# Order of the expert tiles, the wait of their loads, and the place of the weight split in a one-core adaLN block

## The chip, the cores and the metric

The kernel runs on one core of a Trainium2 chip. The metric is the device time of a launch in microseconds (us), lower is better. TensorE is written PE, VectorE DVE, ScalarE ACT, GpSimd POOL and SyncE SP, as in the profile.

## The reference, cut to what matters

```python
mod = (silu(c) @ wmod).reshape(32, 6, 1, 128)
sa, ca, ga, sb, cb, gb = mod[:, 0] ... mod[:, 5]      # ga, gb kept away from zero
h = layernorm(x) * (1 + ca) + sa                      # x: 32 x 256 x 128
x = x + ga * memory_attention(h)                      # 32x32 state, a scan over 256 time steps
h = layernorm(x) * (1 + cb) + sb
x = x + gb * moe(h)

def moe(h):                                           # 8 experts, each token uses 2
    p = softmax(h @ Wg + bg);  w, idx = top_k(p, 2);  w = w / sum(w)
    y = sum over the two: w * (gelu(h @ W1[e] + b1[e]) @ W2[e] + b2[e])   # 128 -> 512 -> 128
```

There are 8192 tokens, so 16384 pairs of a token and an expert.

## The kernel before, in words

The 8192 tokens are 64 chunks of 128, taken in 16 **groups** of 4 chunks (`NG = 16`, `BC = 4`). The kernel has three stages.

**Attention steps.** The loop `for w in range(NG + 2)` stands once in the program of each engine. Step w does the attention of group w, the second layer norm of group w−1 and the expert choice of group w−2, and the order within a step is written out by hand on each engine. DVE finds the two best experts of each token (`best_two`), makes one-hots, adds them to `T` (`taken`) and sums them to running counts (`counted`). PE makes the rank of each pair within its expert (`ranks`), and DVE the row number `pos` (`placed`, L730). POOL then writes the group's token rows to `routed` in HBM, eight indirect scatters of 128 rows for each group (L389). A row holds the 128 values and, as its 129th element, where its result belongs. The rows pass through a ring of `RB = 4` buffers; ACT may fill one again (`second_norm`) when the scatters out of it have landed (`rows_out`). In `routed` each expert has its own region.

**The table.** After the last step PE sums the counts (`cnt_ps`), DVE works out how many tiles of 256 rows each expert has, and for each of the 71 tiles its expert and first row (L850 to L868). SP and ACT write a block of padding rows behind each expert's last row (`put_pads`). ACT and DVE split the weights of the eight experts, W1 and W2, into a high and a low part: the high one is a rounding copy on ACT (L499, L505), the low one a subtraction on DVE (L878, L885), 16 pieces of 128x512 each.

**The expert loop.** 71 tiles, expert by expert. SP loads tile n from `routed` into slot n mod 8 (`SLOTS = 8`, `load_tile`). Each engine's program takes tile n through its stations: PE transposes it (L1129), multiplies by W1 in three products (L1141 to L1143) one tile later, by W2 (L1154, L1158) two tiles later and transposes back three tiles later (L1167); ACT does the Gelu (L554), the rounding copy (L559), the bias (L565) and the output copy (L572); DVE copies the tile's weights (L917, L900) and subtracts for the low part of the hidden values (L907, `gl = g − gh`, two inputs in SBUF). POOL scatters the tile's 256 results to `y_rows` with two indirect scatters (`put_y`, L398), with row numbers that stand in the tile's own load slot. So the slot is free for tile n+8 only when these scatters have landed (`tile_out`), and a results buffer (`YSLOTS = 4`) after four tiles. `put_y` stands behind the loop of the routed scatters in POOL's program.

What holds SP's first tile load:

```python
sp.wait_ge(S["table_ready"], 2)
sp.wait_ge(S["pads_in"], 16 * (NE + 1))
for s in range(RB):
    sp.wait_ge(rows_out[s], rows_sent(s, NG))     # all 128 scatters
```

**The tail.** When all results are scattered, SP loads them back in token order (L361), ACT and DVE weight them, POOL adds them to x (L407) and SP stores.

Of the kernel before, what the change touches and what calls it, by code (L numbers as in the profile page):

```python
# [44 lines left out]
SKIP = 1 << 20  # L45
DECAY = 0.99
# [70 lines left out]
def build(nc, x, Wq, Wk, Wv, Wo, gate, M0, Wg, bg, W1, b1, W2, b2, c, wmod,  # L117
          c_square, c_small, c_dest, out, routed, y_rows):
    with ExitStack() as ctx:
# [46 lines left out]
        hT = sb("hT", [P, BC * P])  # L166
        qT = sb("qT", [MEM, 2, BC * P])
        kS = sb("kS", [P, 2, BC, MEM])
# [7 lines left out]
        h2T = sb("h2T", [P, BC * P])  # L176
# [3 lines left out]
        T = sb("T", [P, 2, BC + 1, NE], BF16)  # L180
# [6 lines left out]
        cnt_i = sb("cnt_i", [P, NE], I32)  # L187
        tiles_f = sb("tiles_f", [P, 3, NE])
        beyond = sb("beyond", [P, 2, NE])
# [4 lines left out]
        tin = rows[:].rearrange("p r k c w -> p (r k c) w")[:, 0:2 * SLOTS, :]  # L194
        tin = tin.rearrange("p (s h) w -> p s h w", h=2)
# [6 lines left out]
        g = stage[:, 0].rearrange("p (b f) -> p b f", b=2)  # L202
        gh = sb("gh", [P, 2, FB * TR], F32R)
# [56 lines left out]
        def norm_columns(n):  # L260


            return slice(0 if has(n) else BC, 2 * BC if has(n - LAG) else BC)

# [27 lines left out]
        def _(sp):  # L292
# [36 lines left out]
            put_pads(sp, range(0, NE // 2))  # L329
# [3 lines left out]
            sp.wait_ge(S["pads_in"], 16 * (NE + 1))  # L333
            for s in range(RB):
                sp.wait_ge(rows_out[s], rows_sent(s, NG))

            def load_tile(j):
                at_least(sp, S["th_ps"], j.n - SLOTS + 1)
                settle(sp)

                at_least(sp, tile_out[j.place % YSLOTS], y_left(j, SLOTS))
                settle(sp)
                row = sp.value_load(tile_row[0:1, bass.ds(j.n, 1)], min_val=0, max_val=PAD_ROW)
# [66 lines left out]
        def _(act):  # L410
# [24 lines left out]
            def transposed(g):  # L435
                act.wait_ge(S["hT_ps"], g + 1)
                at_least(act, S["v_ps"], g)
                act.activation(hT[:], bank[0][:], ACT.Copy).then_inc(S["hT_ready"], 1)
# [22 lines left out]
            def transposed2(p):  # L461
                act.wait_ge(S["h2T_ps"], p + 1)
                at_least(act, S["lg_ps"], p)
                act.activation(h2T[:], bank[5][:], ACT.Copy).then_inc(S["h2T_ready"], 1)
# [30 lines left out]
            def split_w1(i):  # L495

                act.wait_ge(S[f"w1_in{i}"], 16)
                for e in range(i * NE // 2, (i + 1) * NE // 2):
                    act.activation(W1hl[:, e, 0], W1hl[:, e, 1].bitcast(F32), ACT.Copy).then_inc(S["split_hi"], 1)  # L499

            def split_w2(i):
                act.wait_ge(S[f"w2_in{i}"], 16)
                for e in range(i * NE // 2, (i + 1) * NE // 2):
# [7 lines left out]
            for w in range(NG + 2):  # L511
# [3 lines left out]
                if has(l):  # L515
                    transposed2(l)
                if has(w):
# [26 lines left out]
            put_pads(act, range(NE // 2, NE))  # L544
# [48 lines left out]
        def _(dve):  # L593
# [99 lines left out]
            def taken(l, c):  # L693
                after(c)
                dve.tensor_tensor(T[:, l % 2, 0:BC, :], oh[:, 0], oh[:, 1], ALU.add).then_inc(S["t_ready"], 1)

            def counted(l):
                b = l % 2
                dve.wait_ge(S["t_ready"], l + 1)
                at_least(dve, S["cum_ready"], l)  # L700
                with nc.allow_low_precision(reason="counts of at most one per chunk, up to 64: exact"):
                    dve.tensor_reduce(T[:, 1 - b, BC, :], T[:, b].rearrange("p c e -> p e c"), AX_X,
                                      ALU.add).then_inc(S["cum_ready"], 1)

# [91 lines left out]
            for w in range(NG + 2):  # L796
# [51 lines left out]
            cnt = bank[7][:, 0:NE]  # L848
            dve.wait_ge(S["zeroed"], 3)
            dve.tensor_tensor(padpos[:], cnt, expert_base, ALU.add).then_inc(S["pads_ready"], 1)  # L850
            then(dve.tensor_scalar(cnt_i[:], cnt, float(TR - 1), None, ALU.add))

            tiles, upto, jump = tiles_f[:, 0, :], tiles_f[:, 1, :], tiles_f[:, 2, :]
# [337 lines left out]
```

## Time and profile before

| | us |
|---|---|
| median of 3 runs | 519.61 (518.8 to 520.64) |
| the profiled execution: its time, and the span of the trace | 522.14, 519.9 |
| PE, DVE, ACT, POOL busy | 406.6, 415.1, 397.0, 303.3 |
| attention steps, first to last | about 12 to 194 |
| first tile load | 226.4 |
| loads of y | from 479.3 |

All starts below are microseconds from the start of the span. A timeline row has the start, the duration, the engine, the line, the operation, what it writes and reads, how many instructions are merged in the row, and in brackets how long the engine was idle before it and what ended that. A POOL row of an indirect scatter shows the time that POOL itself needs, not the landing of the data. PEclk is the clock that was granted to TensorE, as a share of 2.4 GHz.

### The profile page before, as it was taken

How to read it: one execution, taken by the hardware profiler on the slowest of the kernel's cores; microseconds unless marked ns; L12 is line 12 of the kernel's file. 1: busy time of each engine (PE TensorE's matmuls, PEld its weight loads, DVE VectorE, ACT ScalarE, POOL GpSimd, SP SyncE). 2: the span in 40 equal slices, each digit the busy share in tenths (PEclk: the TensorE clock that was granted, in tenths of full speed). 3: DMA queues.
4: the chain of work that ended last, by engine and by line, in shares of the span. 5: the costliest groups of instructions: out<-in, count | busy, mean ns of one | idle time of the engine just before them, and what ended most of it. 6: DMA issues, size and time to landing. Idle time of an engine off the chain costs nothing.

```text
span 519.9 us, 11448 instructions
## 1 busy us (share of the span) xinstructions
PE 406.6 (78%) x3127; PEld 363.3 (70%) x3127; DVE 415.1 (80%) x1343; ACT 397.0 (76%) x956; POOL 303.3 (58%) x294
## 2 busy tenths in 40 slices
PE   3699999999999730029999999999999999991000
PEld 2367777777777620029999999999999999991000
DVE  5548988988988847227999999999999999980694
ACT  3358788788787664008999999999999999991761
POOL 0000777777777777721555565565666656886474
PEclk9969999999999955559999999999999999997555
DMA  4964111111111114131222223322222222210998
GB/s 125 320 156 118 49 53 49 47 54 49 48 53 48 55 52 135 52 83 28 73 85 80 80 82 83 85 79 77 77 76 70 79 76 77 78 45 26 390 347 231
DMA packets 56169, 50.32 MB, mean 97 GB/s; under 512 B 8441, under 2 KB 45733, under 8 KB 56112
## 3 DMA queue, kind: packets, MB, share of 16 engines
q1 hardware_dynamic: 45616, 31.68, 21.9%
q0 software_dynamic: 8640, 17.06, 9.7%
q10 hardware_dynamic: 1856, 0.90, 0.7%
q8 instruction: 25, 0.41, 0.4%
q14 instruction: 32, 0.26, 0.2%
HBM read 27.16 MB, written 23.37 MB: 97 GB/s over the span
## 4 chain that ended last, share of the span: by engine, by line
PE 39%; ACT 20%; issue 15%; POOL 14%; DVE 7%; DMA 2%; ACTq 0%; POOLq 0%; DVEq 0%; SPq 0%
POOL routed L389 13%; ACT stage L554 12%; PE bank L1154 5%; ACT att L565 4%; DVE bank L938 3%; PE bank L1158 3%; PE bank L1005 3%; PE kv L1021 3%; PE bank L1065 2%; PE bank L1045 2%; PE bank L1056 2%; ACT hn L572 2%; PE bank L981 2%; PE kv L1141 2%; PE kv L1143 2%
## 5 line engine op out<-in xcount | busy, mean ns | idle before, releaser
L398 POOL DMA_INDIRECT y_rows<-hn,rows x142 | 147.6, 1039 | 106.3 <-ACT hn L572 83.3
L389 POOL DMA_INDIRECT routed<-rows,pos x128 | 134.6, 1051 | 88.1 <-DVE pos L730 49.4
L907 DVE TENSOR_TENSOR gl<-stage,gh 128x1024 fp32r<-128x1024 f32 x71 | 86.6, 1219 | 4.4 <-ACT gh L559 4.3
L554 ACT ACTIVATE stage<-kv,bs 128x256 f32<-128x256 f32 x144 | 56.6, 475 | 34.3 <-PE kv L1143 33.8
L1154 PE MATMUL bank<-gh,W2s 128*128 128x256 f32 x568 | 79.8, 282 | 1.3 <-ACT hn L572 1.2
L559 ACT ACTIVATE gh<-stage 128x1024 fp32r<-128x1024 f32 x71 | 75.4, 1061 | 2.2
L1154 PEld LDWEIGHTS bank<-gh,W2s 128*128 128x128 f32 x568 | 73.0, 189 | 1.6 <-issue 1.6
L900 DVE CAST W2s<-W2hl 128x1024 fp32r x71 | 49.3, 694 | 9.5 <-PE bank L1158 0.5
L554 ACT ACTIVATE stage<-bank,bs 128x256 f32<-128x256 f32 x140 | 54.9, 476 | 0.6
L1129 PE MATMUL bank<-square,rows 128*128 128x128 f32 x142 | 27.9, 279 | 32.4 <-DMA rows<-routed 32.4
L917 DVE CAST W1s<-W1hl 128x1024 fp32r x71 | 48.6, 685 | 0.6 <-issue 0.6
L1141 PE MATMUL kv<-th,W1s 128*128 128x256 f32 x144 | 44.4, 308 | 1.6 <-DVE bs L924 1.6
L1158 PE MATMUL bank<-gl,W2s 128*128 128x256 f32 x284 | 45.6, 282 | 0.0
L914 DVE CAST th<-bank 128x256 fp32r<-128x256 f32 x71 | 29.7, 419 | 18.9 <-PE bank L1129 18.9
L1141 PE MATMUL bank<-th,W1s 128*128 128x256 f32 x140 | 42.8, 306 | 0.0
L1143 PE MATMUL kv<-th,W1s 128*128 128x256 f32 x144 | 41.2, 286 | 0.0
L1129 PEld LDWEIGHTS bank<-square,rows 128*128 128x128 f32 x142 | 17.9, 143 | 33.1 <-issue 32.3
L1142 PE MATMUL kv<-tl,W1s 128*128 128x256 f32 x144 | 41.0, 285 | 0.0
L1143 PE MATMUL bank<-th,W1s 128*128 128x256 f32 x140 | 39.6, 283 | 0.0
L1142 PE MATMUL bank<-tl,W1s 128*128 128x256 f32 x140 | 39.4, 282 | 0.0
L1158 PEld LDWEIGHTS bank<-gl,W2s 128*128 128x128 f32 x284 | 38.9, 188 | 0.2 <-DVE gl L907 0.2
L565 ACT ACTIVATE att<-bank,bs 128x256 f32<-128x256 f32 x71 | 32.5, 457 | 1.9 <-PE bank L1158 1.9
(177 smaller groups left out, 1036.3 us busy)
## 6 DMA issues: line engine op xcount, KB each, us to landing
rows<-routed SPq DMA_DIRECT2D x71, 132.0 KB
X<-in_L_attn_x SPq DMA_DIRECT2D x64, 64.0 KB, 2.2
rows<-y_rows SPq DMA_DIRECT2D x8, 512.0 KB, 7.1
stage<-y_rows SPq DMA_DIRECT2D x8, 512.0 KB, 7.2
out<-X SPq DMA_DIRECT2D x12, 256.0 KB, 6.5
y_rows<-hn,rows POOLq DMA_INDIRECT x142
W1hl<-in_L_ffn_W SPq DMA_DIRECT2D x2, 1024.0 KB, 6.7
routed<-rows,pos POOLq DMA_INDIRECT x128, 2.3
```

Source lines behind the costliest of these rows:

```text
L389: pool.indirect_dma_start(routed, bass.IndirectOffsetOnAxis(pos[:, n % RB, k * BC + j:k * BC + j + 1], 0), rows[:, n % RB, k, j, :], None) ...
L398: pool.indirect_dma_start(y_rows, bass.IndirectOffsetOnAxis(tin[:, j.place, h, D:D + 1].bitcast(I32), 0), ysb[:, j.place % YSLOTS, h, :], ...
L554: act.activation(g[:, b, f * TR:(f + 1) * TR], bank[2 + 2 * b + f // 2][:, f % 2 * TR:(f % 2 + 1) * TR], ACT.Gelu, bias=bs[:, j.place % 4, ...
L559: act.activation(gh[:, b, :], g[:, b, :], ACT.Copy).then_inc(S["gh_ready"], 1)
L565: act.activation(yT[:, b, :], bank[6 + b][:, 0:TR], ACT.Identity, bias=bs[:, j.place % 4, FB:FB + 1]).then_inc(S["yT_ready"], 1)
L900: dve.tensor_copy(W2s[:, b], W2hl[:, bass.ds(expert.pop(j.n) * FB, FB), :]).then_inc(S["w2_copied"], 1)
L907: dve.tensor_tensor(gl[:, b, :], g[:, b, :], gh[:, b, :].bitcast(F32), ALU.subtract).then_inc(S["gl_ready"], 1)
L1141: pe.matmul(hid, w1h, th[:, b, :], start=True, stop=False)
L1142: pe.matmul(hid, w1h, tl[:, b, :], start=False, stop=False)
L1143: pe.matmul(hid, w1l, th[:, b, :], start=False, stop=True).then_inc(S["mm1"], 1)
L1154: pe.matmul(y, W2s[:, b, f, i * D:(i + 1) * D], gh[:, b, f * TR:(f + 1) * TR], start=(f == 0 and i == 0), stop=False)
L1158: ins = pe.matmul(y, W2s[:, b, f, 0:D], gl[:, b, f * TR:(f + 1) * TR], start=False, stop=(f == FB - 1))
```

## The change

Four things change. First, the table orders the tiles not by expert but by the group that completes them: for each of 17 stages (after each of the 16 groups, and at the end the partly filled tiles) and each expert, it counts the whole tiles up to there. Of the first g groups' pairs at least `4·g − 7` tiles of 256 rows are whole, whatever the choice of experts was. Second, SP's load of tile n waits only for the scatters of as many groups as that bound needs (`whole_after`). The paddings move to SP, one ahead of each of the loads 8 to 15, and are waited for at tile 53. SP's loop over tiles is written out. Third, the split of the weights moves from behind the attention steps into them, two pieces in the steps 2 and 3 and one in each of the steps 4 to 15 (`split_high` on ACT behind `transposed2`, `split_low` on DVE ahead of `best_two`). Fourth, the load slots `tin` move out of the ring `rows`, which is still being scattered, to a new `arena` in which hT, h2T, qT and kS stand before. `T` keeps the counts of all groups.

```diff
+NSEG = (NG + 1) * NE
...
+        arena = sb("arena", [P, 4 * BC * P + 2 * BC * MEM])
+        hT, h2T = arena[:, 0:BC * P], arena[:, BC * P:2 * BC * P]
...
-        tin = rows[:].rearrange("p r k c w -> p (r k c) w")[:, 0:2 * SLOTS, :]
-        tin = tin.rearrange("p (s h) w -> p s h w", h=2)
+        tin = arena[:, 0:2 * SLOTS * ROWW].rearrange("p (s h w) -> p s h w", h=2, w=ROWW)
...
+        def splits(w):
+
+            return {2: (0, 1), 3: (2, 3)}.get(w, (w,) if 4 <= w < NG else ())
...
-            put_pads(sp, range(0, NE // 2))
 
 
             sp.wait_ge(S["table_ready"], 2)
-            sp.wait_ge(S["pads_in"], 16 * (NE + 1))
-            for s in range(RB):
-                sp.wait_ge(rows_out[s], rows_sent(s, NG))
+
+            def whole_after(count):
+
+
+                return 4 * BC * count * P // 2 // TR - (NE - 1) if count < NG else NTILE
+
+            stored = [0]
 
             def load_tile(j):
+                while whole_after(stored[0]) <= j.n:
+                    buffer = stored[0] % RB
+                    stored[0] += 1
+                    sp.wait_ge(rows_out[buffer], rows_sent(buffer, stored[0]))
+                if SLOTS <= j.n < SLOTS + NE:
+                    put_pads(sp, (j.n - SLOTS,))
+                if j.n == whole_after(NG - 1):
+                    sp.wait_ge(S["pads_in"], 16 * (NE + 1))
                 at_least(sp, S["th_ps"], j.n - SLOTS + 1)
...
-            run_steps(sp, NTILE, SLOTS, load_tile)
+            straight(NTILE, SLOTS, load_tile)
...
                 if has(l):
                     transposed2(l)
+                for i in splits(w):
+                    split_high(i)
                 if has(w):
                     queries_keys(w)
...
-            for i in range(2):
-                split_w1(i)
-            for i in range(2):
-                split_w2(i)
...
-            put_pads(act, range(NE // 2, NE))
...
                 if normed(f):
                     last.then_inc(S["ln_var"], 1)
+                for i in splits(w):
+                    split_low(i)
                 if has(l):
                     kl = best_two(l)
...
+            then(dve.tensor_scalar(whole_i, whole_i, TR.bit_length() - 1, None, ALU.logical_shift_right))
+            then(dve.tensor_copy(whole[:, 1:, :], whole_i))
+            then(dve.tensor_tensor(jump.rearrange("p (g e) -> p g e", e=NE), whole[:, 1:, :], whole[:, 0:NG + 1, :],
+                                   ALU.subtract))
+            then(dve.tensor_tensor_scan(upto, square[:, 2 * P:2 * P + 1].broadcast_to((P, NSEG)), jump, 0.0,
+                                        ALU.mult, ALU.add))
...
+            mark(dve.tensor_scalar(beyond[:, 0], upto, tile_id[:, 0:1], None, ALU.is_le))
...
+            then(dve.tensor_reduce(tab[:], beyond, AX_X, ALU.add))
...
-            for e in range(NE):
-                split_w1(e)
-            for e in range(NE):
-                split_w2(e)
...
-            pe.matmul(bank[7][:, 0:NE], ones[:], T[:, NG % 2, BC, :], start=True, stop=True).then_inc(
+            pe.matmul(bank[7][:, 0:NG * NE], ones[:], T[:, 1:, BC, :], start=True, stop=True).then_inc(
                 S["cnt_ps"], 1)
```

The table's arithmetic on DVE has 19 instructions from the counts to the columns where there were eleven, nine of them over 136 columns (17 stages by 8 experts) or 272 instead of 8. The new functions `split_high(i)` and `split_low(i)` do piece i of the sixteen, `i % 8` being the expert and W1 coming first.

## Rows read from the trace of the kernel before

**Rows 1.** The page's slices: busy tenths of an engine, 40 slices of 13 us.

```profile
PE   3699999999999730029999999999999999991000
...
POOL 0000777777777777721555565565666656886474
```

**Rows 2.** Busy time of each engine, last positions to first tile load.

```profile
193.98:226.44 32.46, 0.63 (x4) 0.32 (x4) 13.32 (x34) 7.20 (x13) 23.25 (x24) 0.50 0.27 84
```

**Rows 3.** Waits of SP, whole trace: for what, total, times, longest.

```profile
SPq L335 <- DMA routed<-rows,pos: 26.5, 2, 16.4
```

**Rows 4.** Timeline of SP's DMA issues, 165 to 240.

```profile
195.12 3.91 SPq L282 DMA_DIRECT2D routed<-padrow  x4
226.44 8.43 SPq L344 DMA_DIRECT2D rows<-routed  x8
```

**Rows 5.** Timeline of POOL, 50 to 224.

```profile
50.95 1.54 POOL L389 DMA_INDIRECT routed<-rows,pos  x1 [49.41 <-DVE pos L730]
...
60.37 1.64 POOL L389 DMA_INDIRECT routed<-rows,pos  x1 [0.30 <-issue]
...
202.53 1.50 POOL L389 DMA_INDIRECT routed<-rows,pos  x1 [0.30 <-issue]
...
223.28 0.96 POOL L389 DMA_INDIRECT routed<-rows,pos  x1 [0.30 <-issue]
```

**Rows 6.** Timeline of ACT, two steps and the splits.

```profile
54.36 0.74 ACT L446 ACTIVATE qT<-bank 32x128 f32<-32x128 f32 x4 [0.67 <-PE bank L1005]
...
64.04 0.74 ACT L446 ACTIVATE qT<-bank 32x128 f32<-32x128 f32 x4 [0.67 <-PE bank L1005]
...
189.75 4.25 ACT L499 ACTIVATE W1hl<-W1hl 128x512 fp32r<-128x512 f32 x8
```

**Rows 7.** Timeline of DVE, one step and the splits.

```profile
66.34 0.39 DVE L679 MAX8 top<-bank 128x8 f32<-128x8 f32 x4 [1.01 <-PE bank L1026]
...
200.71 4.95 DVE L878 TENSOR_TENSOR W1hl<-W1hl 128x512 fp32r<-128x512 f32 x8
```

**Rows 8.** Timeline of DVE, the table.

```profile
193.97 0.15 DVE L851 TENSOR_SCALAR cnt_i<-bank 128x8 int32<-128x8 f32 x1
...
196.05 0.26 DVE L865 TENSOR_TENSOR pairw<-top 128x64 f32<-128x64 f32 x1
...
197.01 0.21 DVE L868 CAST tile_row<-bank 1x71 int32<-1x71 f32 x1
```

**Rows 9.** Timeline of PE, transposes of tiles 0, 8 and 70.

```profile
228.83 0.66 PE L1129 MATMUL bank<-square,rows 128*128 128x128 f32 x2 [32.01 <-DMA rows<-routed]
...
255.84 0.38 PE L1129 MATMUL bank<-square,rows 128*128 128x128 f32 x2
...
461.30 0.38 PE L1129 MATMUL bank<-square,rows 128*128 128x128 f32 x2
```

**Rows 10.** Timeline of DVE, L907 and copies, and of POOL.

```profile
236.76 1.23 DVE L907 TENSOR_TENSOR gl<-stage,gh 128x1024 fp32r<-128x1024 f32 x1 [2.46 <-ACT gh L559]
...
256.55 1.22 DVE L907 TENSOR_TENSOR gl<-stage,gh 128x1024 fp32r<-128x1024 f32 x1
...
427.05 0.69 DVE L917 CAST W1s<-W1hl 128x1024 fp32r x1
...
435.51 1.22 DVE L907 TENSOR_TENSOR gl<-stage,gh 128x1024 fp32r<-128x1024 f32 x1
...
426.87 0.99 POOL L398 DMA_INDIRECT y_rows<-hn,rows  x1 [1.05 <-ACT hn L572]
...
436.05 1.73 POOL L398 DMA_INDIRECT y_rows<-hn,rows  x1 [0.30 <-ACT hn L572]
```

**Rows 11.** Output copy of tile 66 on ACT, its last scatter, and the tail.

```profile
462.11 0.37 ACT L572 ACTIVATE hn<-bank 128x256 f32<-128x256 f32 x1
...
465.87 1.52 POOL L398 DMA_INDIRECT y_rows<-hn,rows  x1 [0.30 <-ACT hn L572]
...
479.34:519.90 40.56, 0.00 (x0) 0.00 (x0) 27.75 (x80) 19.87 (x64) 20.19 (x16) 0.50 0.96 311
```

More of the change, by code:

```diff
@@ L202, in build, with scratch @@
         g = stage[:, 0].rearrange("p (b f) -> p b f", b=2)
+        def scratch(i, n):
+            return stage[:, 1, i * 2 * P:i * 2 * P + n]
+        whole_i = scratch(0, NSEG).bitcast(I32).rearrange("p (g e) -> p g e", e=NE)
+        whole = scratch(1, NSEG + NE).rearrange("p (g e) -> p g e", e=NE)
+        upto, first_row, jump = scratch(2, NSEG), scratch(3, NSEG + 1), scratch(4, NSEG)
+        beyond = stage[:, 1, 5 * 2 * P:5 * 2 * P + 2 * NSEG].rearrange("p (i k) -> p i k", i=2)
+        seg_i = scratch(7, 2).bitcast(I32)
         gh = sb("gh", [P, 2, FB * TR], F32R)
@@ L463, in transposed2 @@
                 at_least(act, S["lg_ps"], p)
-                act.activation(h2T[:], bank[5][:], ACT.Copy).then_inc(S["h2T_ready"], 1)
+                act.activation(h2T, bank[5][:], ACT.Copy).then_inc(S["h2T_ready"], 1)
             def values(g):
@@ L855, in _ @@
-            then(dve.tensor_copy(tiles, cnt_i[:]))
-            mark(dve.tensor_scalar(jump, tiles, float(-TR), float(REG), ALU.mult, ALU.add))
-            then(dve.tensor_tensor_scan(upto, square[:, 2 * P:2 * P + NE], tiles, 0.0, ALU.mult, ALU.add))
-            then(dve.tensor_tensor(beyond[:, 0], tile_id, upto, ALU.is_ge))
+            mark(dve.tensor_copy(whole_i[:, 0:NG, :], cnt))
+            mark(dve.memset(whole[:, 0, :], 0.0))
+            then(dve.tensor_scalar(whole_i[:, NG, :], cnt[:, NG - 1, :], float(TR - 1), None, ALU.add))
@@ new lines, in _ @@
+            first = first_row[:, 0:NSEG].rearrange("p (g e) -> p g e", e=NE)
+            mark(dve.memset(first_row[:, NSEG:], float(PAD_ROW)))
+            then(dve.tensor_tensor(first, whole[:, 1:, :], upto.rearrange("p (g e) -> p g e", e=NE), ALU.subtract))
+            mark(dve.tensor_scalar(beyond[:, 0], upto, tile_id[:, 0:1], None, ALU.is_le))
+            then(dve.scalar_tensor_tensor(out=first, in0=first, scalar=float(TR), in1=expert_base.rearrange(
+                "p (a e) -> p a e", a=1).broadcast_to((P, NG + 1, NE)), op0=ALU.mult, op1=ALU.add))
@@ L1004, in projections @@
                 at_least(pe, S["m_ready"], n * BC)
-                pe.matmul(bank[1][0:2 * MEM, :], wqkv[:, 0:2 * MEM], hT[:], start=True, stop=True).then_inc(
+                pe.matmul(bank[1][0:2 * MEM, :], wqkv[:, 0:2 * MEM], hT, start=True, stop=True).then_inc(
                     S["qk_ps"], 1)
@@ L1078, in ranks @@
                           start=True, stop=False)
-                pe.matmul(r, ones[:], T[:, b, BC:, :].broadcast_to((P, BC, NE)), start=False, stop=False)
+                pe.matmul(r, ones[:], T[:, n, BC:, :].broadcast_to((P, BC, NE)), start=False, stop=False)
                 for j in range(BC - 1):
-                    pe.matmul(r[:, j + 1:, :], ones[:], T[:, b, j:j + 1, :].broadcast_to((P, BC - 1 - j, NE)),
+                    pe.matmul(r[:, j + 1:, :], ones[:], T[:, n, j:j + 1, :].broadcast_to((P, BC - 1 - j, NE)),
                               start=False, stop=False)
-                pe.matmul(r, tri[:], T[:, b, 0:BC, :], start=False, stop=True).then_inc(S["rk_ps"], 1)
+                pe.matmul(r, tri[:], T[:, n, 0:BC, :], start=False, stop=True).then_inc(S["rk_ps"], 1)
             for w in range(NG + 2):
```

67 lines of the change are left out of this document (30 added, 37 removed).

## The prediction

> **What bounds the kernel now.** I read the page first for where the engines stand still: PE has two empty slices near the middle while POOL stays busy [rows 1]. The busy time of that stage says it in microseconds: of the 32.5 us between the last positions and the first tile load PE works 0.6, ACT 7.2, DVE 13.3 and POOL 23.3, which with 0.30 us behind each of its 24 scatters is nearly all of it [rows 2]. The waits of SP name the cause: 26.5 us for the scatter of rows into `routed` (L335) [rows 3]. Its first tile load goes out at 226.44 [rows 4], 3.16 us after the last scatter's start at 223.28 [rows 5].
>
> POOL's own timeline shows that it is late long before. Its 128 scatters start between 50.95 and 223.28, 1.357 us apart in the mean; eight take 10.9 us, and a step produces eight in 9.68 (54.36 to 64.04) [rows 5, 6]. A free scatter takes 0.96 us and the next starts 0.30 behind it, 1.26 from start to start; in a step one scatter takes 1.64 (60.37). So when the table's arithmetic begins, at 193.97 [rows 8], POOL still has 23 scatters to start. In the expert loop PE sets the pace, 3.31 us a tile: tile 8 begins at 255.84 and tile 70 at 461.30, 62 tiles in 205.5; tile 0 began at 228.83, 27.0 ahead of tile 8 [rows 9].
>
> **What the change removes.** The first 45 tiles need only groups 0 to 12 (4·13 − 7 = 45); the 23 scatters still to start at 193.97 are of the groups 13 to 15, so those tiles' rows are in `routed` by about 196. So the loads no longer wait for the last scatter but for the table. The 16 weight splits leave the gap: ACT 4.25 us for eight [rows 6] and DVE 4.95 us for eight, and as much for the rest [rows 7]. In the old gap both lay under POOL's scatters and were worth nothing; now that SP doesn't wait for POOL they would count, and they are gone from there.
>
> **Splits in the steps.** ACT: 4.25/8 = 0.53 us, put between the h2T copy and the q copy, where ACT stands 0.67 us waiting for PE (64.04) [rows 6]. DVE: 4.95/8 = 0.62 us, put behind the statistics, where DVE stands 1.01 us waiting for the logits (66.34) [rows 7]. One split per step costs nothing; the cover is these two waits. The steps 2 and 3 have two: ACT lacks 0.4 us, DVE 0.2. I take +0.4 us, and it moves POOL's first scatter. If the cover is not real, the price is 0.62 us in each of 14 steps, 8.7 us: the upper bound.
>
> **The table.** It grows from 8 to 136 columns and by about seven instructions. The old chain runs from 193.97 to 196.05 in eleven instructions, 0.19 us each. A subtraction over 64 columns takes 0.26 against 0.15 for an addition over eight, so 136 columns cost 0.3 to 0.4 [rows 8]. Nine wide instructions at 0.4 and nine narrow ones at 0.19 are 5.3 us against 2.1: +3.2. Bounds: +1.4 (seven instructions more at 0.19) and +6. The table was ready at 197.22; now 197.2 + 0.4 + 3.2 = 200.8. SP then issues; of the 3.16 us between a scatter's start and the load behind it I take 0.9 for that (bounds 0 and 3.16). From issue to PE's first transpose it is 228.83 − 226.44 = 2.39 [rows 4, 9]. Tile 0 begins at 204.1 against 228.83. The Exp, the pair weights and the table load for Gelu lie beside SP's issue, the load and PE's first products.
>
> **Where the 24.7 us stop.** Tile loads 8 and up reuse slot 0 and wait until tile 0's outputs are scattered, since the slot holds their row numbers. Those scatters stand behind the rest of the routed ones on POOL, in program order. By PE's pace tile 8 would begin at 204.1 + 27.0 = 231.1. By POOL: last routed scatter done 224.24, +0.4 for its late start, −0.54 because one scatter that the splits made longer (202.53, 1.50 us [rows 5]) isn't any more: 224.1; the tile's second scatter starts 0.3 + 1.26 later, at 225.7; 3.16 from there to the load's issue and 2.39 to PE: 231.2. The two meet, so without more the gain is 255.84 − 231.2 = 24.6 us.
>
> There is more. From 436 to 466 every tile has one scatter of 1.73 us and one of 0.97, and 0.30 behind each: 3.31, a tile's time. The long one starts while DVE's L907 (two inputs in SBUF, 1.22 us) runs, 0.54 us into it, and is longer by what is left of L907 [rows 10]; ten such scatters stand there, all alike. POOL has no free time there, yet never catches up: wherever a backlogged pair of scatters starts, L907 catches one of them and the pair takes 3.31 us instead of 2.53. Before the change that cost nothing, as POOL was idle when tiles began. Now POOL has a backlog when the first L907 comes, 7.9 us after tile 0 begins (236.76 [rows 10] against 228.83), at 212.0. Ten routed scatters are left (223.28 − 9 · 1.26 = 211.9); at 1.655 instead of 1.264 that is +3.9: they end at 228.0. Tile 0's second scatter starts at 228.3 + 1.73 + 0.3 = 230.3, tile 8's load goes out at 233.5 and tile 8 begins at 235.9. Gain there 255.84 − 235.9 = 19.9 us. Bounds of this term are 0 (beside DVE's splits, from 200.71 to about 210.7, which have two SBUF inputs too, only the one at 202.53 is longer) and these 4.7; I take 4.7, because it is L907 that they meet.
>
> The Trainium skill ("SBUF — State Buffer", "SBUF: two separate sides") says the port pair that DVE and GpSimd share is an exclusive lock, taken by two-SBUF-input operations and by two-port copies alike. For L907 the trace agrees (+0.76 us). For the copies it doesn't show it: the scatter at 426.87 lies over the 1024-element copy L917 (427.05) and takes 0.99 [rows 10].
>
> **After tile 8.** A pair of scatters per tile, 3.31, keeps up with PE exactly. L907 of a tile begins 7.3 us after the tile (tile 6: 256.55 [rows 10], two tiles of 3.31 ahead of tile 8's 255.84). If tile k's first scatter meets the L907 of tile k+3, its second starts 3·3.31 + 7.3 + 0.5 + 1.73 + 0.3 = 19.8 us after tile k; tile k+8, 26.5 us after it, needs that start by 26.5 − 5.55 = 20.9. That holds with 1.1 us to spare, so PE runs at 3.31. The end of the last scatters counts, not PE's: there POOL ended tile 66 4.9 us behind its output copy (462.48 to 467.39 [rows 11]); now 19.8 + 0.97 − 14.4 = 6.3 (tile 66 began at 461.30 − 4 · 3.31 = 448.06, and its copy ended 14.4 later): −1.4. Gain 19.9 − 1.4 = 18.5.
>
> **Moves that cost nothing.** Eight paddings on SP ahead of loads 8 to 15: a padding takes 0.98 us of SP (3.91/4), a load 1.05 (8.43/8) [rows 4], together 2.03 in a tile's 3.31. Behind them waits only the next load. If loads are the bound there, 8 × 0.98 = 7.8 us at most. The two granted-clock levels: PE is at 0.50, 1.2 GHz, in the gap [rows 2], and starts its tiles so in either kernel. The tail (loads of y, sums, stores, 40.6 us from 479.34 [rows 11]) is unchanged.
>
> **Sum.** Own time of the profiled execution 522.14 (span 519.9) − 18.5 = 503.6. It lies 0.5% above the median of the runs, so the median goes from 519.61 to 519.61 × 503.6/522.14 = 501.2.
>
> **Rivals.**
> - *POOL is not held by L907 while it finishes* (for it: the scatters beside the splits; against it: rows of 436 to 466). Gain 24.6, 495.1 us.
> - *The splits lengthen the steps.* If each split is paid, +8.7, 510 us. Against it: the two idle times named.
> - *The slots and POOL drive each other.* If tile k's second scatter is the one held, and by the L907 of tile k+4, tile k+8 begins 7.3 + 1.3 (L907's end) + 0.97 (the scatter) + 4.58 (5.55 − 0.97) = 14.15 us behind tile k+4, 3.54 a tile, and PE's lateness keeps POOL late. Over 62 tiles +14.3, 515.5 us. For it: a pause of POOL of 2 us is enough to start it; against it: the 1.1 us to spare.
> - *Slower than before: copies hold POOL too.* Then both scatters of a backlogged tile wait, the second for a copy of 0.69: 2.53 + 0.76 + 0.69 = 4.0 us per tile. POOL sets the pace, and 62 × 0.69 = 42.8 us are lost against 18.5 won: 543.8. It decides against the change from a pace of 3.31 + 18.5/62 = 3.61 us. The scatter of 0.99 us over a copy speaks against it. The two-port copies of the Trainium skill's page on SBUF would bring this about.
> - *No effect*: loads still wait for all scatters, or POOL's remaining work returns in full at the end: 519.6. Against it: each group's count is reached separately, and POOL stands idle 1.05 us ahead of a tile's first scatter now (426.87 [rows 10]).
>
> **Chances.** The forecast 0.45 (its own range 498 to 505), no hold on POOL 0.2, longer steps 0.13 (with parts of it), mutual drive 0.12, copies hold POOL 0.05, no effect 0.05. The range takes the first four, 494 to 515: below it little is left, above it about 0.1. No change can be told within 0.3% of the time. Faster 0.9, same 0.05, slower 0.05.
>
> **What would show it.** In the profile after: steps of 9.68 us still; POOL's first scatter near 51.4; first tile load near 201.7; routed scatters of over 1.5 us from 212 on, the last ending near 228; a stall of PE of about 4 us ahead of tile 8, and only there; from then 3.31 us per tile with one 1.7 us scatter in each; y loads near 461. The prediction is wrong if steps are over 9.9 us, if SP's loads wait in every tile, or if the pace is not 3.31.

## The result: 506.8 us, the loads come 22 us earlier and 13 to 17 us of it remain

| | before | after |
|---|---|---|
| median of 4 runs each (us) | 520.0 (518.8 to 520.64) | 506.82 (502.84 to 509.06) |
| ratio, 95% interval | | 0.9739 (0.969 to 0.9788) |
| the same kernel again, 6 runs beside 17 of before | 521.98 | 505.22, ratio 0.9681 (0.9636 to 0.9726) |
| profiled execution: its time, and the span | 522.14, 519.9 | 509.06, 507.2 |

The change makes the kernel faster by 2.6 to 3.2%. The forecast was 501.2 with a range of 494 to 515. The kernel before takes 519.6 to 522.0 us in its different sets of runs, so ratios are to the runs of before that were made beside it. Lines have moved: the routed scatter is L410 (was L389), `put_y` L419 (L398), L907 is L929, the tile load L365, the transposes L1151, the loads of y L382.

The slices of the page, which answer to [rows 1]:

```profile
PE   3699999999999953594999999999999999991000
...
POOL 0000577777777777787755556555566556885474
...
PEclk9957999999999975598899999999999999997555
```

The two empty slices of PE are gone. In their place stand a 3 and a 5 (190 to 216 us, the end of the steps and the table) and, behind a full slice of tiles, a 4 (228 to 241 us) with the granted clock down to 8. POOL has its 7s and 5s right through: it now works beside the tiles.

POOL's timeline, first scatter, two in the tiles, the last routed one and tile 0's second output scatter, against [rows 5]:

```profile
54.84 1.54 POOL L410 DMA_INDIRECT routed<-rows,pos  x1 [53.28 <-DVE pos L757]
...
222.09 1.76 POOL L410 DMA_INDIRECT routed<-rows,pos  x1 [0.30 <-ACT hn L589]
...
224.16 0.96 POOL L410 DMA_INDIRECT routed<-rows,pos  x1 [0.30 <-issue]
...
232.04 1.75 POOL L410 DMA_INDIRECT routed<-rows,pos  x1 [0.30 <-ACT hn L589]
...
235.39 1.52 POOL L419 DMA_INDIRECT y_rows<-hn,arena  x1 [0.30 <-issue]
```

The DVE rows that end and begin the table (against [rows 8]), and one L929:

```profile
197.93 0.28 DVE L880 CAST stage<-bank 128x128 int32<-128x128 f32 x1
...
202.52 0.16 DVE L904 TENSOR_TENSOR padpos<-bank,small 128x8 int32<-128x8 f32 x1
...
221.58 1.22 DVE L929 TENSOR_TENSOR gl<-stage,gh 128x1024 fp32r<-128x1024 f32 x1
```

The scatter of 222.09 begins inside the L929 of 221.58 and takes 1.76 us; the next one 0.96. SP's issues, against [rows 4], and its first load of y:

```profile
204.78 8.78 SPq L365 DMA_DIRECT2D arena<-routed  x8
...
238.96 0.38 SPq L365 DMA_DIRECT2D arena<-routed  x1
...
466.71 0.89 SPq L382 DMA_DIRECT2D rows<-y_rows  x2
```

PE's transposes of tiles 0, 7, 8, 9 and 70, against [rows 9]:

```profile
207.12 0.66 PE L1151 MATMUL bank<-square,arena 128*128 128x128 f32 x2 [3.83 <-DMA arena<-routed]
...
230.80 0.38 PE L1151 MATMUL bank<-square,arena 128*128 128x128 f32 x2
...
241.33 0.69 PE L1151 MATMUL bank<-square,arena 128*128 128x128 f32 x2 [7.06 <-DMA arena<-routed]
...
246.32 0.38 PE L1151 MATMUL bank<-square,arena 128*128 128x128 f32 x2
...
448.67 0.38 PE L1151 MATMUL bank<-square,arena 128*128 128x128 f32 x2
```

Tile 0 begins 21.7 us earlier than before (228.83 to 207.12), tile 8 14.5 (255.84 to 241.33), tile 70 12.6 (461.30 to 448.67), and the loads of y 12.6 (479.34 to 466.71). So 7.2 us are lost at one stall ahead of tile 8, where PE waits 7.06 us for a load, and 1.9 behind it, where the clock granted to TensorE is down to 1.2 GHz. Tile 9 comes 4.99 us behind tile 8 and not 3.31.

One more difference has nothing to do with the change. The windows 34 to 42 us, in which neither kernel has reached a changed instruction, of after and then of before (columns: length, busy time and count of PE, PEld, DVE, ACT, POOL, granted clock, DMA share, GB/s):

```profile
34.00:42.00 8.00, 7.44 (x26) 4.98 (x26) 1.60 (x11) 4.37 (x14) 0.00 (x0) 0.50 0.43 119
```

```profile
34.00:42.00 8.00, 7.07 (x47) 5.30 (x48) 4.00 (x18) 6.76 (x20) 0.00 (x0) 1.00 0.47 119
```

The clock granted to TensorE is 1.2 GHz in the one and 2.4 GHz in the other, and the first scatter starts at 54.84 instead of 50.95. Over the 14 profiled executions of this study the first scatter starts between 48.62 and 54.84: 54.6 to 54.8 in three of them (clock 0.50 from 26 to 42), 51 in four and 52.7 in one (0.50 from 26 to 34, then up), 48.6 to 49.2 in six (0.78 to 0.85 from 26 to 34). The first two groups each hold an execution of this kernel or of one built from it and one of the kernel before or its like, so it isn't the change that makes them. What does stays open. About 6 us between two executions may be this alone, and below I compare traces by their distance from the first scatter. From there to tile 8 and to the loads of y it was 204.9 and 428.4 us before and is 186.5 and 411.9 after. The change is worth 16.5 us.

### The profile page after: what moved, and what is told of

The parts are those of the page before. It is cut to its first block, busy times and chain, and to the rows that moved or that the text cites. A ratio compares the mean times of both kernels' runs of the same rounds, so it can differ in the third digit from the quotient of the medians.

```text
span 507.2 us, 11312 instructions
## 1 busy us (share of the span) xinstructions
PE 413.4 (82%) x3127; PEld 368.7 (73%) x3127; DVE 416.6 (82%) x1351; ACT 396.8 (78%) x956; POOL 310.3 (61%) x294
## 4 chain that ended last, share of the span: by engine, by line
PE 61%; POOL 9%; ACT 8%; DVE 8%; issue 7%; DMA 4%; SPq 1%; ACTq 0%; POOLq 0%; DVEq 0%
PE bank L1176 11%; POOL routed L410 7%; PE bank L1180 6%; PE kv L1163 3%; PE kv L1165 3%; PE kv L1164 3%; PE bank L1163 3%; PE bank L1165 3%; PE bank L1164 3%; PE bank L1151 3%; DVE bank L960 3%; PE bank L1067 3%; PE bank L1189 3%; PE bank L1087 3%; PE kv L1043 3%
## 5 line engine op out<-in xcount | busy, mean ns | idle before, releaser
L419 POOL DMA_INDIRECT y_rows<-hn,arena x142 | 148.9, 1049 | 82.8 <-ACT hn L589 57.8
L410 POOL DMA_INDIRECT routed<-rows,pos x128 | 140.2, 1096 | 92.0 <-DVE pos L757 53.3
L929 DVE TENSOR_TENSOR gl<-stage,gh 128x1024 fp32r<-128x1024 f32 x71 | 86.5, 1219 | 4.3 <-ACT gh L576 4.3
L922 DVE CAST W2s<-W2hl 128x1024 fp32r x71 | 49.3, 694 | 12.5 <-PE bank L1180 3.7
L939 DVE CAST W1s<-W1hl 128x1024 fp32r x71 | 48.5, 683 | 0.9 <-issue 0.9
L1163 PE MATMUL bank<-th,W1s 128*128 128x256 f32 x140 | 43.5, 311 | 0.0
L1165 PE MATMUL bank<-th,W1s 128*128 128x256 f32 x140 | 40.2, 287 | 0.0
L1151 PE MATMUL bank<-square,arena 128*128 128x128 f32 x142 | 28.2, 282 | 11.5 <-DMA arena<-routed 11.5
L1043 PE MATMUL kv<-wqkv,arena 128*128 128x160 f32 x128 | 32.4, 354 | 0.0
```

What stands on the lines that cost most here:

```text
L410: pool.indirect_dma_start(routed, bass.IndirectOffsetOnAxis(pos[:, n % RB, k * BC + j:k * BC + j + 1], 0), rows[:, n % RB, k, j, :], None) ...
L419: pool.indirect_dma_start(y_rows, bass.IndirectOffsetOnAxis(tin[:, j.place, h, D:D + 1].bitcast(I32), 0), ysb[:, j.place % YSLOTS, h, :], ...
L922: dve.tensor_copy(W2s[:, b], W2hl[:, bass.ds(expert.pop(j.n) * FB, FB), :]).then_inc(S["w2_copied"], 1)
L929: dve.tensor_tensor(gl[:, b, :], g[:, b, :], gh[:, b, :].bitcast(F32), ALU.subtract).then_inc(S["gl_ready"], 1)
L939: dve.tensor_copy(W1s[:, b].rearrange("p h f -> p (h f)"), W1hl[:, bass.ds(e, 1)].rearrange("p a h f -> p (a h f)")).then_inc(S["w1_copied ...
L1163: pe.matmul(hid, w1h, th[:, b, :], start=True, stop=False)
```

## The experiments

Beside the first four kernels here (up to L929 on 8 columns) the kernel before took 521.98 us, beside the next four (from the copies on 8 columns to slots with pieces) 520.12, and beside the last four (from Gelu in PSUM on) 521.94.

**The kernel after, once more.** No edit.

> The changed kernel, unchanged, once more. In its first profile PE ran step 1 at granted clock 0.50 (34.6 to 41), ahead of the first instruction that the change adds, and that made everything up to POOL's first scatter 3.1 us late. Theory: that is chance, so another profile may show step 1 at 1.00, POOL's first scatter near 51.7, tile 8 near 238 and a time of 504 to 506; the median stays near 506. Rival: the changed program causes it, so it is there again and the first scatter again starts at 54.8.

Measured: 505.22 us (500.79 to 505.89), ratio 0.9681 (0.9636 to 0.9726). In the profiled execution the clock of 34 to 42 was 1.00. POOL, then PE's tiles 8 and 9:

```profile
51.19 1.54 POOL L410 DMA_INDIRECT routed<-rows,pos  x1 [49.62 <-DVE pos L757]
...
205.16 1.77 POOL L410 DMA_INDIRECT routed<-rows,pos  x1 [0.30 <-issue]
...
211.70 1.78 POOL L410 DMA_INDIRECT routed<-rows,pos  x1 [0.30 <-issue]
...
228.18 1.75 POOL L410 DMA_INDIRECT routed<-rows,pos  x1 [0.30 <-ACT hn L589]
...
231.52 1.52 POOL L419 DMA_INDIRECT y_rows<-hn,arena  x1 [0.30 <-issue]
...
237.48 0.69 PE L1151 MATMUL bank<-square,arena 128*128 128x128 f32 x2 [7.07 <-DMA arena<-routed]
...
242.87 0.38 PE L1151 MATMUL bank<-square,arena 128*128 128x128 f32 x2
```

The windows of the stall and behind it:

```profile
233.00:240.00 7.00, 2.52 (x12) 2.52 (x13) 1.46 (x3) 0.83 (x3) 5.17 (x7) 0.66 0.36 100
...
240.00:247.00 7.00, 7.00 (x53) 6.96 (x53) 4.37 (x10) 5.93 (x14) 5.00 (x5) 0.85 0.52 150
```

From the first scatter to tile 8 it is 186.3 us, to the loads of y (463.32) 412.1: the same as in the first trace, so the late first scatter there is no part of what the change does. The stall of 7 us ahead of tile 8 is in both traces. In it the granted clock falls (0.66), and tile 8 is worked at 1.2 GHz (0.50 from 237.4 to 242.0): tile 9 comes 5.39 us behind.

**The loads wait for all scatters, as before.** Everything else of the change stays.

```diff
+            for s in range(RB):
+                sp.wait_ge(rows_out[s], rows_sent(s, NG))
             def load_tile(j):
```

> The changed kernel, with the first tile load waiting for all 128 scatters again. Theory (all of the gain is the early loads): first load near 227, 519 to 521, as before. Rival (the splits in the steps or the new order give part of it): below 516.

Measured: 521.27 us, ratio 0.9995 (0.9965 to 1.0025); first scatter at 51.30. SP's first load:

```profile
226.60 8.56 SPq L367 DMA_DIRECT2D arena<-routed  x8
```

It stands where it stood before (226.44). The whole gain comes with the early loads; while they are missing, the longer table, the splits' move and the new buffers together cost and bring nothing that can be measured.

**The splits back behind the steps.** `split_high` and `split_low` of all 16 pieces stand where they stood before; the early loads stay.

```diff
-                for i in splits(w):
-                    split_high(i)           # ACT, in the steps
+            for i in range(2 * NE):
+                split_high(i)               # ACT, behind the steps; DVE's split_low alike
```

> The changed kernel with the sixteen weight splits back behind the attention steps. Theory (tile 8 is bound by POOL, so tile 0 has some 7 us of cover): the splits end near 214, tile 0 begins near 215 instead of 207, nearly all routed scatters are out before the first two-input subtraction, none or little stall is left ahead of tile 8, tile 8 begins at 241 to 242 and the time is within 2 us of the changed kernel. Rival (moving the splits is what pays): 8 to 10 us slower than the changed kernel, 515 to 517.

Measured: 502.88 us, ratio 0.9665 (0.9611 to 0.9719), no worse than after. Its profiled execution is its slowest (509.93) and had the low early clock (first scatter 54.56), so only distances are taken from it. PE's tile 0, and two POOL scatters in the loop:

```profile
214.51 1.09 PE L1152 MATMUL bank<-square,arena 128*128 128x128 f32 x4 [11.32 <-DVE W2hl L729]
...
302.45 0.97 POOL L419 DMA_INDIRECT y_rows<-hn,arena  x1 [0.30 <-issue]
...
303.72 1.74 POOL L419 DMA_INDIRECT y_rows<-hn,arena  x1 [0.30 <-ACT hn L589]
```

Tile 0 comes 160.0 us behind the first scatter instead of 152.1, yet tile 8, without any stall, comes 187.1 behind it, and the loads of y 412.3. PE's own way from tile 0 to tile 8 (27.0 us before) would end at 241.5, and tile 8 comes at 241.66: the later start uses up what is a stall in the kernel after. In this kernel the move of the splits pays nothing. POOL never catches up here: 67 of its scatters begin inside the subtraction and take 1.49 to 1.77 us, one in nearly every tile to the end, as in the two rows above, and all but a few tiles still come at 3.31 to 3.37 us (tile 8 to tile 70 in 207.2 us).

**Which DVE work holds POOL: L929 on 8 of its 1024 columns from tile 2 on.** It leaves out the low part of most hidden values.

```diff
-    dve.tensor_tensor(gl[:, b, :], g[:, b, :], gh[:, b, :].bitcast(F32), ALU.subtract)
+    dve.tensor_tensor(gl[:, b, 0:8], g[:, b, 0:8], gh[:, b, 0:8].bitcast(F32), ALU.subtract)   # tiles 2 and up
```

> The changed kernel, with DVE's subtraction gl = g - gh (1024 columns) done on 8 columns from the third tile on; the low part of the hidden values is left out. Theory (this subtraction holds POOL): from tile 2 on the routed scatters take 0.96 us, the last of them ends about 4 us earlier, the stall ahead of tile 8 shrinks by that, and late in the loop no scatter of 1.7 us is left; time 4 to 5 us below the changed kernel. Rival (the weight copies hold POOL): scatters of 1.6 to 1.8 us stay, and the time stays within 1.5 us.

Measured: 498.83 us (497.86 to 500.34), ratio 0.9586 (0.9535 to 0.9637). The last routed scatter and tile 8:

```profile
223.22 0.99 POOL L410 DMA_INDIRECT routed<-rows,pos  x1 [0.30 <-ACT hn L589]
...
231.42 0.44 PE L1155 MATMUL bank<-square,arena 128*128 128x128 f32 x2 [2.64 <-DMA arena<-routed]
```

The stall is 2.64 us instead of 7.07, tile 9 follows at the pace (234.79), and the loads of y come 405.0 us behind the first scatter. The hold by L929 costs 7 us of trace: 4 up to tile 8 and 3 behind it, where the clock no longer falls (2 us) and POOL's last scatters are not held (0.9 us: 17.15 from tile 70 to the loads of y instead of 18.06).

**The weight copies on 8 columns from tile 2 on** (L922 and L939; it leaves out the change of weights).

```diff
-    dve.tensor_copy(W2s[:, b], W2hl[:, bass.ds(expert.pop(j.n) * FB, FB), :])
+    dve.tensor_copy(W2s[:, b, 0:1, 0:8], W2hl[:, bass.ds(expert.pop(j.n) * FB, 1), 0:8])       # W1s alike
```

> The changed kernel, with DVE's two copies of a tile's weights (1024 columns each, from SBUF to SBUF) done on 8 columns from the third tile on; those tiles use stale weights. Theory (the two-input subtraction holds POOL): the pairs of 1.75 and 0.96 us stay, the last routed scatter ends within 1.5 us of the changed kernel's 230, the stall ahead of tile 8 stays at 6 to 7 us, time within 1.5 us of 505. Rival (the copies hold POOL as much): scatters of 0.96 to 1.1 us, stall under 4 us, below 502.

Measured: 502.85 us (501.94 to 504.79), ratio 0.9675 (0.9642 to 0.9707). POOL, and tile 8:

```profile
218.60 1.74 POOL L410 DMA_INDIRECT routed<-rows,pos  x1 [0.30 <-issue]
...
234.81 0.69 PE L1159 MATMUL bank<-square,arena 128*128 128x128 f32 x2 [7.00 <-DMA arena<-routed]
```

The scatters of 1.74 stay, and so does the stall; to the loads of y it is 411.9. The time is 2.4 us under the repeat's, but the ratios are equal (0.9675 and 0.9681). The copies of the later tiles are not what makes tile 8 late. Those of tiles 0 and 1, which this kernel keeps, are a part of it, as the section on the prediction shows.

**L929 in four pieces of 256 columns**, meant to let POOL in between.

```diff
+    for q in range(4):
+        at = slice(q * TR, (q + 1) * TR)
+        ins = dve.tensor_tensor(gl[:, b, at], g[:, b, at], gh[:, b, at].bitcast(F32), ALU.subtract)
```

> The changed kernel, with the subtraction gl = g - gh in four pieces of 256 columns. Theory (a waiting scatter gets in at the end of one instruction, so four short ones hold it for 0.3 us at most): scatters of 1.3 us at most under the subtraction, the stall ahead of tile 8 at 3 to 4 us, 500 to 502. Rival (POOL waits for all pieces): scatters of 1.75 us stay, 505.

Measured: 507.55 us (506.09 to 508.2), ratio 0.9755 (0.9731 to 0.9779), slower than the repeat of the whole L929 (0.9681), if not than its first runs (0.9739). Tile 8 comes 186.5 us behind the first scatter, as in the repeat (186.3), but the loads of y 415.9 instead of 412.1. A group of pieces and the scatter that begins inside it; a copy with the pieces behind it, and the scatter beside them; and a later scatter that begins inside such a copy (at 250.86):

```profile
208.56 1.43 DVE L931 TENSOR_TENSOR gl<-stage,gh 128x256 fp32r<-128x256 f32 x4 [2.45 <-ACT gh L576]
...
209.06 1.09 POOL L410 DMA_INDIRECT routed<-rows,pos  x1 [0.30 <-issue]
...
224.89 0.68 DVE L922 CAST W2s<-W2hl 128x1024 fp32r x1
...
225.49 1.42 DVE L931 TENSOR_TENSOR gl<-stage,gh 128x256 fp32r<-128x256 f32 x4
...
224.99 2.97 POOL L410 DMA_INDIRECT routed<-rows,pos  x1 [0.30 <-issue]
...
250.95 1.46 POOL L419 DMA_INDIRECT y_rows<-hn,arena  x1 [0.30 <-issue]
```

On the hold the expectation was mostly right. The scatter of 209.06 begins inside the second piece, with 0.93 us of pieces still to come, and takes 1.09: it gets in between two pieces. So do 13 of the 14 scatters that begin inside a second or third piece (0.97 to 1.10). The fourteenth (212.36) takes 1.97, and that of 224.99, which begins inside the copy, takes 2.97, to 227.96, past the end of the pieces at 226.91; that of 250.95, which begins inside such a copy too, takes 1.46. The kernel with twelve slots and pieces has the same two long ones (1.97 and 2.98). Why these two wait longer stays open. With them the last routed scatter ends 179.3 us behind the first one's start, where it was 178.7 in the repeat, and the pieces gain nothing up to tile 8.

What they cost lies behind tile 8. Together they take 1.42 us instead of 1.22, and a pair of tiles 6.74 to 6.82 us instead of 6.62 (240.62, 247.44, 254.18, 260.92). From 260 to 420 DVE is busy for 158.8 of the 160 us, in the repeat for 153.1, and POOL still has pauses of about 0.95 us there, so it is not late. So it is the longer work of DVE and not a longer hold that fits the loss.

**Twelve load slots instead of eight**, so that tiles 8 to 11 need no slot of tiles 0 to 3 and tile 12 is the first to reuse one. The four lie in a part of `stage` that is free by then.

```diff
-SLOTS = 8
+SLOTS = 12
```

> Twelve load slots alone, the subtraction whole. Theory (POOL is the bound as long as it has a backlog, and gets two scatters out per tile, whatever slots there are): the stall at tile 8 is gone but ACT waits at tile 4's output copy and a stall comes at tile 12, and the time stays at 503 to 506. Rival (the slot rule alone is the bound): no stall, 497.

Measured: 504.07 us (502.14 to 507.92), ratio 0.9704 (0.9658 to 0.975), no better than the repeat (0.9681). PE's tiles 8 and 9 with what lies between, and ACT at the stall:

```profile
231.80 0.38 PE L1152 MATMUL bank<-square,stage 128*128 128x128 f32 x2
...
236.67 2.05 PE L1177 MATMUL bank<-gh,W2s 128*128 128x256 f32 x8 [3.06 <-ACT hn L590]
...
239.79 0.38 PE L1152 MATMUL bank<-square,stage 128*128 128x128 f32 x2
...
236.15 0.38 ACT L590 ACTIVATE hn<-bank 128x256 f32<-128x256 f32 x1 [3.44 <-DMA y_rows<-hn,arena]
```

The wait for a load is gone, and the next buffer takes its place: ACT waits 3.44 us for the results buffer of tile 0, whose output scatters stand behind POOL's routed ones, and PE waits 3.06 us for ACT. The stall has moved by one tile, from 8 to 9, and not to tile 12 as expected: tile 8 starts at 231.80 without one, and tile 9 at 239.79, 7.99 us behind it. That is 187.1 us behind the first scatter (52.74), where it was 191.7 in the repeat. Again POOL sets it. The granted clock falls here too: it is 0.50 from 236.4 to 239.7.

PE stays 4.7 us ahead of the repeat up to tile 70 (389.4 us behind the first scatter, not 394.1), but the loads of y come 410.0 behind it, only 2.1 earlier. POOL has no pause from here to the end, with a scatter of about 1.74 in nearly every tile, and the loads of y stand 20.6 us behind tile 70 instead of 18.1. This is the end lag that the prediction had.

**Twelve slots and L929 in pieces.** Both edits above.

> Twelve load slots instead of eight, and the subtraction in four pieces. Theory (both what holds POOL and the slot wait are gone): no stall ahead of tile 8 or 12, PE at 3.31 us per tile from tile 4 on, tile 8 near 230, 496 to 498. Rival (four result buffers or POOL's pace take over): a stall appears at tile 12 or ACT waits at its output copies, 500 or more.

Measured: 506.54 us (503.02 to 508.4), ratio 0.9746 (0.9719 to 0.9772). The rival came true: the time is about 9 us above the expectation, and PE waits 2.39 us for ACT between tile 8 (228.46) and tile 9 (234.98, 186.1 us behind the first scatter). The loads of y come 412.6 us behind the first scatter, 3.3 earlier than with the pieces alone, but the times of the two can't be told apart.

**Gelu written in place into PSUM.** L929's counterpart (L931) now reads one operand from PSUM and one from SBUF, so the hold can be taken away with nothing left out. ACT's rounding copy reads PSUM too, and PE may write those banks again only when L931 has read them (it waits for `gl_ready`, not for `gelu`).

```diff
-    act.activation(g[:, b, f * TR:(f + 1) * TR], ...)
+    act.activation(bank[2 + 2 * b + f // 2][:, f % 2 * TR:(f % 2 + 1) * TR], ...)    # over its own input
-    dve.tensor_tensor(gl[:, b, :], g[:, b, :], gh[:, b, :].bitcast(F32), ALU.subtract)
+    dve.tensor_tensor(gl[:, b, :], (kv, kv2)[b][:].rearrange("p a t -> p (a t)"), gh[:, b, :].bitcast(F32), ...)
```

> Edit: the kernel after, with the Gelu of each expert tile written back in place into PSUM, so that the subtraction that makes the low half of h reads one operand from PSUM and one from SBUF; nothing is left out. Theory (the scatters are held by a VectorE subtraction with both inputs in SBUF): no scatter of 1.7 us after tile 0, they stand near 1.0 to 1.15; the last routed scatter ends near 224 to 226, tile 8 comes near 2 to 3 us late instead of 7, and the time is near 499, as it was with that subtraction cut to 8 columns (498.8). Rival 1 (any VectorE operation of that length holds them, whatever its operands): scatters of 1.7 us stay, 505. Rival 2 (the hold goes, but the subtraction or the Gelu is slower from PSUM, and the pace of a tile rises above 3.31 us): 503 to 507 with short scatters.

Measured: 501.29 us (497.6 to 504.52), ratio 0.9599 (0.954 to 0.9658). DVE, POOL, and PE's tiles 8 and 9:

```profile
213.74 0.69 DVE L924 CAST W2s<-W2hl 128x1024 fp32r x1
...
217.76 1.22 DVE L931 TENSOR_TENSOR gl<-kv,gh 128x1024 fp32r<-128x1024 f32 x1
...
213.81 1.45 POOL L412 DMA_INDIRECT routed<-rows,pos  x1 [0.30 <-issue]
...
218.27 0.96 POOL L412 DMA_INDIRECT routed<-rows,pos  x1 [0.30 <-ACT hn L591]
...
233.49 0.44 PE L1153 MATMUL bank<-square,arena 128*128 128x128 f32 x2 [3.03 <-DMA arena<-routed]
...
236.87 0.38 PE L1153 MATMUL bank<-square,arena 128*128 128x128 f32 x2
```

L931 takes 1.22 us, as it did from SBUF. The scatter of 218.27 begins inside it and takes 0.96; so do all five that begin inside an L931 between 50 and 300 us (0.95 to 0.97; one of them begins only 0.01 us into it), where in the repeat's trace seven of seven inside L929 took 1.52 to 1.78. Tile 8 comes 182.3 us behind the first scatter and the loads of y 405.4, as with L929 cut to 8 columns (182.4 and 405.0). So in the subtraction it is the two SBUF inputs that hold POOL, not the time DVE works. The scatter of 213.81 tells the other half: it begins inside the copy of 213.74 and takes 1.45.

**Gelu in PSUM and twelve slots.** Both edits.

> Edit: the kernel with the Gelu kept in PSUM, and four more weight slots (12 for 8), so that tiles 8 to 11 don't wait for a slot; nothing is left out. Theory (POOL is no longer the bound once nothing holds its scatters, and only the slots' reuse makes tile 8 late): no stall ahead of any tile, 2 to 3 us less than without the extra slots, near 496 to 497. Rival (the results buffer of the output scatters, which wait behind the routed ones, makes a tile late anyway, as with 12 slots and held scatters): equal to the run without the extra slots, near 499.

Measured: 495.49 us (492.55 to 496.7), ratio 0.9482 (0.9436 to 0.9529). PE's tile 8, SP's first eight loads, and the first load of y:

```profile
228.44 0.38 PE L1154 MATMUL bank<-square,stage 128*128 128x128 f32 x2
...
198.92 8.71 SPq L368 DMA_DIRECT2D arena<-routed  x8
...
451.47 0.88 SPq L385 DMA_DIRECT2D rows<-y_rows  x2
```

PE runs from tile 4 on (215.07) at 3.31 to 3.38 us a tile without a stall. The loads of y come 402.3 us behind the first scatter, 9.8 less than in the repeat. (The expectation's "weight slots" are the load slots.) This is the best version: 5.2% under the kernel before, where the change alone brought 2.6 to 3.2%.

**The same with the splits back behind the steps.**

> Edit: the kernel with Gelu in PSUM and 12 slots, but with the weight splits behind the attention steps, as in the kernel before; nothing is left out. Theory (moving the splits paid nothing in the kernel after only because the queue of scatters absorbed what it gave; once that queue doesn't bind, the tiles' start does): tile 0 near 214.5 instead of 203.3 and the time 7 to 10 us above the run with the splits in the steps. Rival (something else still takes it up, such as the results buffers): equal within 2 us.

Measured: 501.68 us (500.24 to 503.85), ratio 0.9615 (0.9569 to 0.9662), 6.2 us above the run with the splits in the steps. PE's tiles 0 and 8, SP's first load of y:

```profile
208.92 1.09 PE L1155 MATMUL bank<-square,arena 128*128 128x128 f32 x4 [11.33 <-DVE W2hl L732]
...
235.86 0.38 PE L1155 MATMUL bank<-square,stage 128*128 128x128 f32 x2
...
458.86 0.88 SPq L385 DMA_DIRECT2D rows<-y_rows  x2
```

Both executions have nearly the same early clock (first scatter 49.00 and 49.19), and tile 8 is 7.4 us later here, the loads of y 7.4 too. The expectation was 7 to 10. So the move of the splits is worth 6 to 7 us once POOL doesn't bind, and nothing while it does.

**Gelu in PSUM in the kernel before.**

> Edit: the kernel before, with the Gelu kept in PSUM; nothing is left out. Theory: in it no tile works while routed scatters are under way, and tile 8's stall and the held scatters are few, so the edit is worth 0 to 2 us (518 to 520 beside 520). Rival (the hold costs through the whole run of tiles): 5 us or more faster.

Measured: 521.06 us (518.96 to 523.89), ratio 0.9985 (0.9952 to 1.0018). From the first scatter (54.64) to the loads of y (482.48) it is 427.8 us, before 428.4. The holds stood only in the last tiles there, from 436 on [rows 10]. Without them the loads of y follow tile 70 by 17.1 us instead of 18.0, which the times can't show.

## Why the prediction was right, and where its terms were off

**Bound and sign.** That POOL's scatters held the first load and that the loads would leave them behind held: with that one wait put back the gain is 0 (521.27). The time, 506.8 and 505.2, lies in the range, 4 to 6 us above the forecast and just above the 498 to 505 that the forecast itself was given.

**Splits in the steps: +0.4.** Right in kind. Steps still take 9.68 us. With the same early clock the first scatter is at 51.19 in the repeat and was at 50.95: +0.24; with and without the splits in the steps (495.5 and 501.7 us) 49.19 and 49.00: +0.19. From the first scatter to the first instruction of the table it is 142.9 us in the repeat and 143.0 before. The rival of longer steps (8.7 us) is out. That they would pay by themselves was not costed apart; they don't, here.

**The table: +3.2, first load at 201.7, tile 0 at 204.1.** The DVE rows give 197.93 to 202.68, 4.75 us, against the 5.3 I had for the new chain, so it grew by 2.6 and not 3.2; the first load and tile 0 were 0.8 us earlier than said (200.91 and 203.27 in the repeat).

**POOL holds tile 8: the mechanism was right, the hold was too small.** Forecast: last routed scatter ends at 228.0, tile 8 at 235.9. Repeat: 229.93 and 237.48. Tile 8 1.6 us later and tile 0 0.8 earlier than said make the stall 7.07 us where I had forecast one of about 4. (The prediction's "ten such scatters, all alike" of before are nine of 1.72 to 1.74 and one of 1.52; the term doesn't change by it.) The five scatters that begin inside L929 lose 3.98 us against 0.96 each, where I had 3.9 for ten at a mean. What failed is the sentence that the trace doesn't show a hold by copies. The scatter of 426.87 [rows 10] did lie over a copy, but began 0.18 us before it. What counts is whether a scatter begins inside the DVE instruction; then it is longer by about what is left of it, with the two exceptions of the kernel with pieces. In the repeat the scatters of 205.16, 207.24 and 213.78 begin inside the weight copies L939 and L922 and lose 0.81, 0.66 and 0.45: 1.92 us, nearly all of what the last routed scatter is late by (2.1 us, both counted from the first scatter). So the rule of the Trainium skill that I set aside ("SBUF — State Buffer", "SBUF: two separate sides": two-port copies take the shared port pair as well, and whichever of the two engines starts first has it for the whole instruction) agrees with these rows, with the free scatter of 426.87 that began ahead of its copy, and with the 0.96 us beside an instruction that reads PSUM. The pace rival built on it (4.0 us a tile, 543.8) was nevertheless wrong: POOL, once late, starts one scatter of each pair inside L929 and the other behind L929 but not inside a copy, so the pair takes 3.31 and not 4.0.

**After tile 8.** I had 224.9 us from tile 8 to the loads of y (223.5 as before and 1.4 of end lag). It was 225.8 in the repeat and 225.4 in the first trace, but made up otherwise. The end lag was nil: from tile 70 to the loads of y 18.04 us in both kernels, since the stall gave POOL time to catch up: in the repeat it ran free, with scatters of 0.97 to 1.00, from 248 until 417. So the sign that I named, one scatter of 1.7 us in each tile, did not show until then; it shows in the kernels with the splits back and with twelve slots, where no long stall comes first, and in the latter the end lag does too (2.6 us). Instead the stall itself cost 1.7 to 2.1 us after it was over, as the granted clock fell in it and tile 8 ran at 1.2 GHz. I had not asked what a stall does to the clock. How long one has to be is not shown: the waits of 2.64 and 3.03 us (tile 8 at 231.42 and 233.49) left it at 1.00, and the next tile came 3.37 and 3.38 behind, while those of 2.39 and 3.06 us with twelve slots brought it to 0.50. The pace was 3.31 from there. It was the same with the splits back and with twelve slots, where POOL stays late through the loop: the rival of mutual drive (3.54 a tile) is out.

**The sum.** For the first trace: loads of y at 466.71 against 460.8 forecast. 3.4 of the 5.9 us are the first scatter (54.84 against 51.4, the early clock), 2.0 the hold up to tile 8 (186.5 against 184.5), 0.4 the stretch behind it, where 1.4 of end lag that did not come and 1.7 of low clock that I had not foreseen nearly cancel: that part is luck. The first scatter goes with the execution and is no term of the change.

**The rival without a hold (495.1)** was not what the kernel did, but its 495.1 is near what the kernel takes with the hold of the subtraction removed and the slots widened (495.5). That is partly chance, as the slots were no part of the rival; with the hold removed alone it is 501.3.

## What to carry to other kernels

When a wait is removed, ask which queue was behind it and price the rest of the way by that queue: here two different edits (splits back, smaller copies) left tile 8 at 186 to 187 us behind POOL's first scatter, and a third (more slots) moved the stall by one tile, to 187. An edit that pays nothing may pay once the bound is gone (the splits: 0, then 6 us), so edits that look dead are to be tried again behind the one that moves the bound. Where an engine with a backlog shares time with another, compare when its instructions begin with what the other runs at that moment; that two rows overlap says nothing.

## What the runs showed of the hardware

- An indirect scatter on POOL takes 0.96 us, and 1.52 to 1.78 when it begins about the middle of a DVE subtraction of 1.22 us with two SBUF inputs; with one of the inputs in PSUM it takes 0.95 to 0.97 (five scatters) and the subtraction is as fast. If it begins inside a copy of 0.69 us between SBUF tensors, it takes up to 1.77.
- POOL gets in between DVE subtractions that stand back to back: 13 of 14 scatters that begin inside the second or third of four quarters take 0.97 to 1.10 us. One took 1.97, and one that began in the copy ahead of them 2.97, and why stays open.
- A PE stall of 7 us brings the granted clock down to 1.2 GHz for the tile behind it (2.1 us more). Of the shorter waits those of 2.39 and 3.06 us did so too, and those of 2.64 and 3.03 us didn't, so it is not the length of the wait alone.
- The clock granted in the first 42 us differs between executions (0.50 or 1.00 from 34 to 42 us), and the first scatter stands between 48.6 and 54.8 us.
